# A graph-layer kernel: messages two half tiles ahead of TensorE, sort work ahead of VectorE's tile waits, gathers that wait only for their own buffers

**Profile.** The page is one execution under the profiler, slowest core; times in us unless marked ns, Lnnn a source line. Parts: engine busy times, 40 slices in busy tenths (PEclk is TensorE's granted clock), DMA queues, the critical chain, the costliest instruction groups (busy, mean ns, idle before and its releaser), DMA issues.

```text
span 1735.7 us, 23327 instructions
## 1 busy us (share of the span) xinstructions
PE 1642.9 (95%) x7947; PEld 1333.2 (77%) x7947; DVE 1146.1 (66%) x2055; ACT 564.2 (33%) x943; POOL 689.1 (40%) x641
## 2 busy tenths in 40 slices
PE   8789999999999999997999999899998999999997
PEld 7667888888877777775778787777776778888886
DVE  4644565555537776765878787388787867556486
ACT  3211111111113333332556555255555542111100
POOL 1000277777740000004777675377777543000000
PEclk9888999999999999998999999999999999999999
DMA  6220344244322122125777774667777484334643
GB/s 234 76 79 32 115 123 140 69 146 114 83 90 85 38 88 88 37 86 194 239 242 205 232 221 145 217 192 248 223 217 250 136 297 149 131 135 164 266 160 110
DMA packets 111207, 264.56 MB, mean 152 GB/s; under 512 B 20422, under 2 KB 20662, under 8 KB 110960
## 3 DMA queue, kind: packets, MB, share of 16 engines
q0 software_dynamic: 38256, 104.17, 21.2%
q1 hardware_dynamic: 38880, 87.69, 14.8%
q10 hardware_dynamic: 33952, 71.20, 10.9%
HBM read 199.49 MB, written 77.86 MB: 160 GB/s over the span
## 4 chain that ended last, share of the span: by engine, by line
PE 81%; DVE 5%; issue 4%; DMA 4%; POOL 3%; ACT 2%; DVEq 1%; ACTq 0%; SPq 0%; POOLq 0%
PE PG L693 54%; PE PG L838 6%; PE PG L812 5%; PE PG L903 5%; PE PM L704 3%; PE PM L715 2%; PE PM L716 2%; PE PM L750 1%; DMA RAW<-y,REC 1%; POOL XLO L642 1%; POOL records L580 1%; DVEq L1372 1%; DVE WLO L1153 1%; DMA WORK<-y,REC 1%; PE PM L733 1%
## 5 line engine op out<-in xcount | busy, mean ns | idle before, releaser
L693 PE MATMUL PG<-WHI,XHI 128*128 128x512 f32 x1600 | 645.0, 403 | 0.7 <-DVE WLO L1153 0.6
L693 PE MATMUL PG<-WLO,XHI 128*128 128x512 f32 x1600 | 632.5, 395 | 0.0
L693 PE MATMUL PG<-WHI,XLO 128*128 128x512 f32 x1600 | 631.7, 395 | 0.0
L693 PEld LDWEIGHTS PG<-WHI,XHI 128*128 128x128 f32 x1600 | 306.6, 192 | 67.1 <-DVE WLO L1153 1.2
L693 PEld LDWEIGHTS PG<-WHI,XLO 128*128 128x128 f32 x1600 | 305.7, 191 | 66.1
L693 PEld LDWEIGHTS PG<-WLO,XHI 128*128 128x128 f32 x1600 | 306.7, 192 | 61.9
L1153 DVE TENSOR_TENSOR WLO<-WRAW,WHI 128x512 fp32r<-128x512 f32 x176 | 120.9, 692 | 234.6 <-ACT WHI L946 232.0
L953 ACT ACTIVATE STAGE<-PG 128x512 f32<-128x512 f32 x200 | 118.4, 592 | 450.7 <-PE PG L693 450.5
L619 POOL DMA_INDIRECT WORK<-y,REC x184 | 206.1, 1120 | 83.8 <-issue 45.2
L580 POOL DMA_INDIRECT records<-RREC,IDX x160 | 210.6, 1317 | 61.0 <-issue 43.7
L619 POOL DMA_INDIRECT RAW<-y,REC x184 | 205.1, 1115 | 67.1 <-issue 43.6
(11 more groups left out here) (255 smaller groups left out, 2282.1 us busy)
## 6 DMA issues: line engine op xcount, KB each, us to landing
y<-STAGE ACTq DMA_DIRECT2D x200, 256.0 KB, 2.5
WRAW<-in_L_gnn_weight_dram SPq DMA_DIRECT2D x30, 1024.0 KB, 8.4
EDGE_ROWS<-edge_rows POOLq DMA_DIRECT2D x10, 1000.0 KB, 6.3
WORK<-y SPq DMA_DIRECT2D x15, 512.0 KB, 3.9
WRAW<-in_L_gnn_w_gate_dram SPq DMA_DIRECT2D x6, 1024.0 KB, 10.0
WORK<-x SPq DMA_DIRECT2D x10, 512.0 KB, 4.7
WORK<-in_x_dram SPq DMA_DIRECT2D x9, 512.0 KB, 3.5
XROWS<-in_x_dram SPq DMA_DIRECT2D x9, 512.0 KB
```

The lines of the kernel that those rows point to most:

```text
L693: last = pe.matmul(PG[:, bank, :], lhs[:, k, t * P:(t + 1) * P], rhs[:, j % 2, k, :], start=(k == 0 and n == 0), stop=(k == KT - 1 and n = ...
```

**Timings so far.**

- median of 3 runs: 1739.72 us (1736.9 to 1740.22)
- the profiled execution: 1737.48 us
- its span, first to last instruction: 1735.7 us
- TensorE busy: 1642.9 us, 95% of the span
- VectorE busy: 1146.1 us, 66%
- GpSimd busy: 689.1 us, 40%
- ScalarE busy: 564.2 us, 33%
- TensorE's mean granted clock: 0.979

**Reference program.**

```python
out = x @ root + bias                       # first layer, u
for r in range(8):                          # 8 edge types
    mask = (edge_type == r)
    sums = segment_sum(x[src] * mask, dst)
    cnt  = segment_sum(mask, dst)
    out  = out + sums / max(cnt, 1) @ weight[r]
z = concat([u, x]) @ w_gate + b_gate
x = layernorm(x + tanh(u) * z + x * (1 - z))
h = x @ W                                   # second layer
out = segment_sum(h[src] * dinv[src] * dinv[dst], dst) + b   # with self loops
x = layernorm(x + relu(out))
```

**Change tried.** Six edits:

1. LANEHOT gets 128 columns a block instead of 125, the last three cleared once; the look-up's matmuls then have 128 weight columns and write 128 partitions.
2. On VectorE, `sort_step(q)` comes ahead of tile q's x_low and w_low.
3. In the message runs, ScalarE and VectorE do the messages of TensorE's step s in their own step s - 2, behind that step's eviction and w_low.
4. The gathers of run 0 wait for `rows_free`, set when the row buffers are cleared, instead of `work_clear`; in run 1 `rows_free` is set once the record addresses are moved on to the second half.
5. The row buffers that do not overlap the counts (raw[4:]) are cleared ahead of the wait for the counts' store.
6. The step numbers: setup 149 to 148; counts 153..230 to 151..224; sums of run 0 at 233 to 226; run 0 from 236 to 235 (its end, 313, stays); run 1 from 323 to 324 (its end, 397, stays).

```diff
-SETUP_STEP = 149
-COUNT_FROM, COUNT_TO = 153, 230
-RUN0_FROM, RUN0_TO = 236, 313
-RUN1_FROM, RUN1_TO = 323, 397
+SETUP_STEP = 148
+COUNT_FROM, COUNT_TO = 151, 224
+RUN0_FROM, RUN0_TO = 235, 313
+RUN1_FROM, RUN1_TO = 324, 397
-SUMS0_STEP, SUMS1_STEP = 233, 321
+SUMS0_STEP, SUMS1_STEP = 226, 321
+LEAD = 2
+def ahead(pairs):
+    return {s - LEAD: these for s, these in pairs.items()}
...
-        LANEHOT = place("LANEHOT", [P, CHUNK, EPART], F16, "split_lo")
+        LANEHOT = place("LANEHOT", [P, CHUNK, P], F16, "split_lo")
...
-                pool.wait_ge(work_clear, run + 1)
+                pool.wait_ge(rows_free, run + 1)
...
-                    pe.matmul(PM[0:EPART, 0, e * 2 * NT:(e + 1) * 2 * NT], hot,
+                    pe.matmul(PM[:, 0, e * 2 * NT:(e + 1) * 2 * NT], hot,
...
 # ScalarE's steps
-                    if run is not None:
-                        for pair in pairs.get(s, ()):
-                            message(pair, run)
                     if s % 2 == 0:
...
                         store_y(i, jt)
-                    if run is None:
-                        for pair in pairs.get(s, ()):
+                    for pair in pairs.get(s, ()):
+                        if run is None:
                             take_counts(pair, pair)
+                        else:
+                            message(pair, run)
...
-            steps(RUN0_FROM, RUN1_FROM, RUN0_PAIRS, 0)
-            steps(RUN1_FROM, TURN_STEP, RUN1_PAIRS, 1)
+            steps(RUN0_FROM - LEAD, RUN1_FROM - LEAD, ahead(RUN0_PAIRS), 0)
+            steps(RUN1_FROM - LEAD, TURN_STEP, ahead(RUN1_PAIRS), 1)
...
+                if c == 0:
+                    V.memset(LANEHOT[:, :, EPART:P], 0.0)
-                V.tensor_scalar(LANEHOT[:, :, :], EDGE_ROWS[:, 0, :]...
+                V.tensor_scalar(LANEHOT[:, :, 0:EPART], EDGE_ROWS[:, 0, :]...
...
             for q in range(SORT_TILES):
+                sort_step(q)
                 if q + 2 < NT:
                     x_low(q + 2)
                 w_low_next(q // TILES_BODY, q % TILES_BODY)
-                sort_step(q)
...
+            for row in raw[4:]:
+                V.memset(row, 0.0)
             dve.wait_ge(count_out, 16)
-            for row in raw:
-                V.memset(row, 0.0)
+            for row in raw[:4]:
+                last = V.memset(row, 0.0)
+            last.then_inc(rows_free, 1)
             start_sums(0)
-            steps(SUMS0_STEP, RUN0_FROM)
+            steps(SUMS0_STEP, RUN0_FROM - LEAD)
...
-            steps(RUN0_FROM, SUMS1_STEP, RUN0_PAIRS, lambda pair: message_step(pair, 0))
+            steps(RUN0_FROM - LEAD, SUMS1_STEP, messages=ahead(RUN0_PAIRS), run=0)
             dve.wait_ge(agg_out, 16)
-            V.tensor_scalar(REC[:, :, 0], REC[:, :, 0], float(YROWS), None, ALU.add)
+            V.tensor_scalar(REC[:, :, 0], REC[:, :, 0], float(YROWS), None, ALU.add).then_inc(rows_free, 1)
             start_sums(1)
-            steps(SUMS1_STEP, RUN1_FROM)
-            steps(RUN1_FROM, TURN_STEP, RUN1_PAIRS, lambda pair: message_step(pair, 1))
+            steps(SUMS1_STEP, RUN1_FROM - LEAD)
+            steps(RUN1_FROM - LEAD, TURN_STEP, messages=ahead(RUN1_PAIRS), run=1)
```

More of the change, by code:

```diff
@@ L331, in gnn_resnorm_kernel @@
         work_clear = sem("work_clear")
+        rows_free = sem("rows_free")
         got = [sem(f"got{b}") for b in range(2 * SLOTS)]
@@ L746, in look_up @@
                     hot = LANEHOT[:, e, :]
-                    pe.matmul(PM[0:EPART, 0, e * 2 * NT:(e + 1) * 2 * NT], hot,
+                    pe.matmul(PM[:, 0, e * 2 * NT:(e + 1) * 2 * NT], hot,
                               START_16[:, e, :, :].rearrange("p a g -> p (a g)"), start=True, stop=True)
                     for part in range(2):
-                        last = pe.matmul(PM[0:EPART, 1 + e // 6, e % 6 * NKEY:(e % 6 + 1) * NKEY], hot, COUNT_16[:, part, :],
+                        last = pe.matmul(PM[:, 1 + e // 6, e % 6 * NKEY:(e % 6 + 1) * NKEY], hot, COUNT_16[:, part, :],
                                          start=(part == 0), stop=(part == 1))
@@ L1020, in _ @@
                 w_high_next(0, jt)
-            steps(SUBSTEPS, RUN0_FROM, COUNT_PAIRS)
+            steps(SUBSTEPS, RUN0_FROM - LEAD, COUNT_PAIRS)
             act.wait_ge(sorted_in, 16)
-            steps(RUN0_FROM, RUN1_FROM, RUN0_PAIRS, 0)
-            steps(RUN1_FROM, TURN_STEP, RUN1_PAIRS, 1)
+            steps(RUN0_FROM - LEAD, RUN1_FROM - LEAD, ahead(RUN0_PAIRS), 0)
+            steps(RUN1_FROM - LEAD, TURN_STEP, ahead(RUN1_PAIRS), 1)
             def gate_high():
@@ L1266, in chunk_starts @@
                 dve.wait_ge(edge_rows_in, 16 * (c + 1))
-                V.tensor_scalar(LANEHOT[:, :, :], EDGE_ROWS[:, 0, :].rearrange("p (e q) -> p e q", e=CHUNK), LANE[:, 0:1], None,
+                if c == 0:
+                    V.memset(LANEHOT[:, :, EPART:P], 0.0)
+                V.tensor_scalar(LANEHOT[:, :, 0:EPART], EDGE_ROWS[:, 0, :].rearrange("p (e q) -> p e q", e=CHUNK), LANE[:, 0:1], None,
                                 ALU.is_equal).then_inc(lanes_ready, 1)
@@ L1416, in message_step, with steps @@
                         msg_add(last, last, run)
-            def steps(start, end, pairs={}, pair_step=None):
+            def steps(start, end, pairs={}, pair_step=None, messages={}, run=None):
                 for s in range(start, end):
@@ L1423, in steps @@
                         w_low_next(s // SUBSTEPS, s % SUBSTEPS // 2 - 1)
+                    for pair in messages.get(s, ()):
+                        message_step(pair, run)
             dve.sem_inc(cells_added, AHEAD)
```

**After the run.** New time over old: 0.9617, so faster.

The median fell from 1739.63 us (8 runs, 1736.9 to 1746.28) to 1673.87 us (8 runs, 1670.9 to 1675.31): ratio 0.9617, 95% interval 0.9603 to 0.963, some 66 us less. The forecast was 1666 us, in a range of 1646 to 1695.

The account below looks back on a forecast made before the run. TensorE, busy for 95% of the span, was taken as the bound, so gains come from its waits, cold stretches and slow small matmuls. 33.3 + 12.5 - 2.9 + 13.5 + 13 + 2 = 71.4 off 1737.5 gives 1666 us, range 1646 to 1695.

Parts of the forecast that it names:

- (a): Tiles 6 to 17: sort work ahead of the tile waits removes stalls and cold matmuls; gain 33.3 us.
- (b): Ten look-ups with 128 weight columns: 1.5 us each instead of 2.76; gain 12.5 us.
- (c): Sorted records, first count pair: GpSimd becomes the slower one, TensorE waits 7.1 us instead of 4.2; loss 2.9 us.
- (d): From counts to first message: more half tiles between cover the 12.5 us wait and cold half tile; gain 13.5 us.
- (e): In run 0, GpSimd's gather pace eats the lead and sets the end; stalls 8 to 12 us, gain 13 us.
- (f): Second message run: first gather still waits for the last tile's store; only the tail, about 2 us, is gained.
- first rival: Message runs: the lead pays in full and both lose most of their stalls; 1641 us, chance 0.12.
- The rule weighed: Gathers: GpSimd shares its SBUF interface with VectorE, so less VectorE idling slows them; 1.01 us against 1.22 each.
- second rival: Message runs: gathers go at the busy pitch, 1.53 us instead of 1.45, costing 28 us; 1694 us, chance 0.08.
- The last one: Message runs: ScalarE stands at an unlanded gather, the next eviction behind it, TensorE's bank full; slower, 1743 us, chance 0.03.

Follow-up runs that it names:

- run 0: Not a follow-up: the kernel's own first stretch of messages, steps 236 to 313 before the change, 235 to 313 after; 271.1 us before.
- experiment 1: Only the sort step moved ahead of the tile's x_low and w_low, on the kernel before the change: median 1701.17 us, ratio 0.9766.
- experiments 6 and 7: Changed kernel with run 0's gathers waiting for work_clear and all eight memsets behind the counts' store again: 1678.68 us (0.9617), repeated 1678.25 us (0.9651).
- Experiment 8: Changed kernel with each unit's 2 MB weight load cut into eight pieces of 256 KB, released a tile apart: 1664.0 us, ratio 0.9564.
- experiment 9: Changed kernel with every fourth gather left out, so results are no longer the layers': 1631.34 us, ratio 0.9346.

**Why the prediction was right, and where not.**

Forecast, then measured between the same points of the two traces, in us of the span (minus is a gain): first loads 0, +2.1; (a) -33.3, -32.7; (b) -12.5, -12.2; (c) +2.9, +0.4; (d) -13.5, -13.0; (e) -13, -7.8; (f) -2, -0.2; behind run 1 0, +0.5. Sums: -71.4 and -62.9. The executions profiled stand 2.15 under the median of before and 0.77 over that of after, so the medians are 65.8 apart. Of the 8.5 us missing, (e) makes 5.2, the first loads 2.1 and (f) 1.8; (c) gave 2.5 back.

**(a)** held: the stall was the copy queued behind w_low, as experiment 1 shows with that order alone, and TensorE doesn't wait for x_low.

**(b)** held in size: 48 matmuls in 1.56 us, 32.5 ns each. The row of the weight loads tells how: 138 ns with 125 columns, before, and 96 with 128.

```profile
L750 PEld LDWEIGHTS PM<-COUNT,LANEHOT 128*125 128x125 f16 x320 | 28.0, 138 | 0.5
```

```profile
L757 PEld LDWEIGHTS PM<-COUNT,LANEHOT 128*128 128x128 f16 x320 | 15.8, 96 | 0.0
```

The Trainium skill (TensorE: Matmul & The Clock Gate, Weight-path perf modes — Fast Weight Load (FWL) and DoubleRow) says that a fast weight load is on by itself when there are 128 weights and the type isn't FP32. The two rows agree with it.

**(c)** The mechanism held: the records' load left at 450.49 (forecast 450.4), set by GpSimd. TensorE, however, got there some 3 us later than forecast, 2.1 of it from the first loads, and so waited 4.3 us, not 7.1. What was lost ahead of the counts thus came off this wait, which is why the 2.9 shrank to 0.4: the sum gained 2.5 us by no merit of its own.

**(d)** held; experiments 6 and 7 show that the half tiles between did it.

**(e) is the step that failed.** It said that GpSimd's pace sets the end of run 0: the ninth gather about 1 us ahead of pair 0, the last one 175 x 1.45 later, its message 6 to 10 us behind. The ninth left 0.7 us ahead (753.83 against 754.52), the last 254.84 later (forecast 253.8), but the half tile after its message started 12.05 us behind (1020.72 - 1008.67), and the stalls came to 15.0 us, not 8 to 12. They weren't GpSimd's mean pace: 13.4 of them stand at unit starts, where a load of weights makes gathers land twice as late; the prediction knew those landings, but only as evidence for its first rival. After the last such stall, at half tile 301, TensorE was itself the later one for the eleven half tiles left. Experiment 8 shortens the late landings and lays GpSimd's pace bare; experiment 9 shows that the pace is why they can't be ridden out.

The Trainium skill (DMA: Bandwidth & Descriptors, Queues, rings and completion order) says that each DMA engine goes round between the queues that have work, packet by packet. By that rule a gather beside a running load gets its turn more slowly, and landings of 6.6 and 8.4 us against 4.0 and 4.2 agree.

**(f)** The mechanism held, the store of tile 159 and GpSimd behind it; the 2 us of the tail did not come.

**The rule weighed** made gathers slower where VectorE idles less. Run 0's took 205.49 / 183 = 1.12 us against 1.10: the direction is there, at 2%, and the second rival's pitch isn't (254.84 / 175 = 1.46 us from one to the next, not 1.53). The first rival is out, run 1 having kept its excess. The last one's sight was there, ScalarE standing 5.37 us at a gather, but no wait of TensorE names an eviction. In that stall it was a high part that stood behind the gather, from 841.75, when its pair was summed, to 844.28. With the high part ahead of the next pair's scaling, that message could have been ready at some 843.1 (841.75 + 0.61 + 0.69 for high and low part, an estimate from the timelines), before TensorE began to wait for it at 843.71. So this order has a share in the stall, 2.08 us here; it was not tried, and how much of the other stalls is its is open.

**What to carry to other kernels.**

Where a stage lives on gathers, compare producer and consumer per item, 2.88 against 2.76 us here: a stage without reserve passes every late transfer on, and what makes transfers late (a bulk load at a fixed point) then shows as stalls at that point, not as a slower pace. Spread the bulk load, and give the stage more steps by taking them from a neighbour with slack, but look what stands behind each wait that moves. An order that makes work wait for more (messages behind evictions) and the lead that pays for it are one edit: half of it cost 72 us.

**What was not expected of the hardware.**

A 256 KB store took 6.41 us beside a load of 2 MB, 2.88 with that load in pieces, and gathers took up to 9.1 us beside it against a median of 4; the same bytes in eight pieces a tile apart cost TensorE 9 to 10 us less in all. The kernel before itself took 1739.1 to 1745.3 us from chip to chip, more than what the lead or the early gathers are worth.
